# Adding the returned expert rows of the last four batches on TensorE, in the PSUM accumulation of the shared expert

**Profiler page.** The page is one execution under the profiler, slowest core; times in us unless marked ns, Lnnn a source line. Parts: engine busy times, 40 slices in busy tenths (PEclk is TensorE's granted clock), DMA queues, the critical chain, the costliest instruction groups (busy, mean ns, idle before and its releaser), DMA issues.

```text
span 462.1 us, 8601 instructions
## 1 busy us (share of the span) xinstructions
PE 403.5 (87%) x2294; PEld 288.3 (62%) x2294; DVE 398.6 (86%) x1430; ACT 262.1 (57%) x568; POOL 295.3 (64%) x309
## 2 busy tenths in 40 slices
PE   2788998899898886979999998999999999999940
PEld 1567777777777776635545556677776677755420
DVE  4666999999889998659999997998889888999987
ACT  3558888777777784345545554555554556544310
POOL 4000577777777777767777777777765556675960
PEclk9999999999999998589999999999999999999975
DMA  7990127322222227823756668787666765118985
GB/s 225 307 194 25 54 75 174 94 76 76 77 72 74 75 76 232 274 71 89 229 166 183 195 177 265 266 263 249 201 177 209 250 205 184 34 54 311 384 244 159
DMA packets 61457, 77.93 MB, mean 169 GB/s; under 512 B 8928, under 2 KB 42592, under 8 KB 61408
## 3 DMA queue, kind: packets, MB, share of 16 engines
q1 hardware_dynamic: 52960, 59.92, 43.8%
q0 software_dynamic: 8448, 17.45, 11.2%
HBM read 50.45 MB, written 26.72 MB: 167 GB/s over the span
## 4 chain that ended last, share of the span: by engine, by line
PE 45%; DVE 41%; issue 6%; ACT 3%; DMA 2%; SPq 2%; DVEq 0%; ACTq 0%
PE bank L1118 20%; PE bank L1141 8%; PE bank L1113 7%; DVE acc L620 3%; PE bank L982 3%; DVE stats L571 3%; DVE act L770 2%; DVE a_all L609 2%; DVE r_idx L647 2%; DVE stats L564 2%; DVE mv L576 2%; DVE lin L762 2%; DVE lin L759 2%; DVE gate_act L749 1%; DVE arena L603 1%
## 5 line engine op out<-in xcount | busy, mean ns | idle before, releaser
L908 POOL DMA_INDIRECT disp<-ynb_all,slot x128 | 127.8, 998 | 84.5 <-DVE slot L679 48.4
L914 POOL DMA_INDIRECT res<-o_sb,ids_of x136 | 137.4, 1010 | 60.0 <-issue 39.6
L1118 PE MATMUL bank<-xT,wt 128*128 128x512 f32 x160 | 80.1, 622 | 4.3 <-issue 2.8
L1118 PE MATMUL bank<-ynT,shared_w 128*128 128x512 f32 x128 | 58.7, 593 | 0.0
L1118 PEld LDWEIGHTS bank<-xT,wt 128*128 128x128 f32 x160 | 28.1, 199 | 26.4 <-issue 21.2
L510 ACT ACTIVATE glu<-gate_act 128x512 f32<-128x512 f32 x50 | 31.4, 628 | 21.6 <-DVE gate_act L752 21.5
L770 DVE SCALAR_TENSOR_TENSOR act<-lin,glu 128x512 f32<-128x512 f32 x50 | 39.7, 794 | 1.7
L1118 PEld LDWEIGHTS bank<-ynT,shared_w 128*128 128x128 f32 x128 | 22.6, 191 | 19.6 <-issue 18.6
L504 ACT ACTIVATE xT<-bank 128x512 f32<-128x512 f32 x34 | 20.3, 597 | 19.2 <-PE bank L982 19.0
L982 PEld LDWEIGHTS bank<-ident,xg_all 128*128 128x128 f32 x136 | 17.5, 145 | 16.8 <-issue 16.8
L1061 PE MATMUL bank<-arena 128*128 128x128 f32 x192 | 27.4, 280 | 0.0
(11 more groups left out here) (209 smaller groups left out, 981.7 us busy)
## 6 DMA issues: line engine op xcount, KB each, us to landing
wt<-wpack SPq DMA_DIRECT2D x20, 386.0 KB, 4.1
arena<-wpack SPq DMA_DIRECT2D x20, 386.0 KB, 4.1
xg_all<-disp SPq DMA_DIRECT2D x25, 260.0 KB, 3.9
ynb_all<-wpack SPq DMA_DIRECT2D x16, 386.0 KB
acc<-in_x SPq DMA_DIRECT2D x16, 256.0 KB, 5.6
ynb_all<-ynb_all SPq DMA_DIRECT2D x16, 256.0 KB, 2.7
arena<-res SPq DMA_DIRECT2D x8, 512.0 KB, 6.1
xg_all<-res SPq DMA_DIRECT2D x8, 512.0 KB, 6.3
```

The costliest lines, as they stand in the source:

```text
L908: pool.indirect_dma_start(out=disp, out_offset=bass.IndirectOffsetOnAxis(ap=slot[:, n, k, c:c + 1], axis=0), in_=ynb[b][:, k, c], in_offse ...
L914: pool.indirect_dma_start(out=res, out_offset=bass.IndirectOffsetOnAxis(ap=ids_of[:, j % 16, c:c + 1], axis=0), in_=o_sb[j % NO][:, c], in ...
L1118: pe.matmul(bank[k][:], w[:, k * P:(k + 1) * P], x, start=True, stop=True).then_inc(up_mm, 1)
```

**Old kernel.**

- median of three executions: 462.68 us
- the profiled execution, its own time: 463.93 us
- its span in the profile: 462.1 us
- TensorE busy: 403.5 us (87%)
- VectorE busy: 398.6 us (86%)
- GpSimd busy: 295.3 us (64%)
- granted TensorE clock, 430 to 440 us: 1.00
- granted TensorE clock, 440 to 450 us: 0.73
- the eight down products of a shared unit, at 436 us: 1.06 us
- the same products of the last unit, at 447.5 us: 1.91 us
- median from issue to landing of a store of `out`: 4.2 us

**Task.**

```python
logits = xt @ gate_w.T
scores = softmax(logits)
idx = top_k(scores + gate_b, 2)[1]
weights = take_along_axis(scores, idx)
cw = sum(one_hot(idx, 8) * weights[..., None], axis=1)
h1 = einsum('td,efd->etf', xt, w1) + b1[:, None, :]
h3 = einsum('td,efd->etf', xt, w3) + b3[:, None, :]
a = swiglu(h1 * h3)
y = einsum('etf,edf->etd', a, w2) + b2[:, None, :]
routed = einsum('te,etd->td', cw, y)
sh = swiglu((xt @ sw1.T + sb1) * (xt @ sw3.T + sb3))
shared = sh @ sw2.T + sb2
x = x + (routed + shared)
```

**Patch.** The last four batches (12 to 15) no longer pass through VectorE's additions. Their returned rows are loaded into four new `back` buffers that lie in the memory of the `o_sb` tiles, right behind the loads of batches 0 to 3 and ahead of those of batches 4 to 7. In the shared unit of such a batch, TensorE multiplies each of the two returned row sets by the identity, into the same PSUM bank in which the down products accumulate. The existing copy of that bank to the residual then holds everything. The wait for `act_ready` in `down` moves behind the bias product, and behind these new products, for all units.

```diff
-EARLY = 9
+EARLY, BY_PE = 9, 12
...
-        o_sb = [sb(f"o_sb{i}", [P, CH, D]) for i in range(NO)]
+        o_all = sb("o_all", [P, NO, CH, D])
+        o_sb = [o_all[:, i] for i in range(NO)]
+
+        o_flat = o_all[:].rearrange("p j c d -> p (j c d)")
+        back += [o_flat[:, 2 * i * TOK:2 * (i + 1) * TOK].rearrange("p (c k d) -> p c k d", k=TOP_K, d=D) for i in range(NB - BY_PE)]
...
             def wait_out(n):
                 if n < EARLY:
                     sp.wait_ge(early_out, n + 1)
+                elif n < BY_PE:
+                    sp.wait_ge(late_out, n - EARLY + 1)
                 else:
-                    sp.wait_ge(late_out, n - EARLY + 1)
+                    sp.wait_ge(rows_done, unit_of_batch(n) + 1)
 
             def results_in(n):
-                if n >= 8:
+                if 8 <= n < BY_PE:
                     wait_out(n - 8)
-                sp.dma_start(back[n % 8][:], res_b[n]).then_inc(back_in[n % 8], 16)
+                i = n % 8 if n < BY_PE else 8 + n - BY_PE
+                sp.dma_start(back[i], res_b[n]).then_inc(back_in[i], 16)
...
-            for n in range(8):
+            for n in range(4):
+                results_in(n)
+            for n in range(BY_PE, NB):
+                results_in(n)
+            for n in range(4, 8):
                 results_in(n)
             for n in range(NB):
                 wait_out(n)
-                if n + 8 < NB:
+                if n + 8 < BY_PE:
                     results_in(n + 8)
                 sp.dma_start(out_b[n], x_chunks(n)).then_inc(stored, 16)
...
-            for n in range(EARLY, NB):
+            for n in range(EARLY, BY_PE):
                 add_choice(n, 0)
                 add_choice(n, 1)
...
             def down(u):
                 kind, i = units[u]
                 r = u % 2
-                pe.wait_ge(act_ready, u + 1)
                 if u >= 2:
                     pe.wait_ge(rows_done, u - 1)
                 if kind == "s":
                     bias_rows(bank[4 + r][:].rearrange("p (c d) -> p c d", d=D), R_SB2)
+                    if i >= BY_PE:
+
+                        pe.wait_ge(back_in[8 + i - BY_PE], 16)
+                        for k in range(TOP_K):
+                            pe.matmul(bank[4 + r][:].rearrange("p (c d) -> p c d", d=D), ident[:], back[8 + i - BY_PE][:, :, k], start=False, stop=False)
+                pe.wait_ge(act_ready, u + 1)
```

More of the change, by code:

```diff
@@ L233, in block_kernel @@
         scattered = [sem(f"scattered{i}") for i in range(NO)]
-        back_in = [sem(f"back_in{i}") for i in range(8)]
+        back_in = [sem(f"back_in{i}") for i in range(8 + NB - BY_PE)]
         left_ready = sem("left_ready")
@@ L783, in take_rows @@
                     dve.tensor_copy(ids_of[:, r % 16], xg[r % 8][:, :, D])
-                    dve.tensor_tensor(o_sb[r % NO][:], got, b2, ALU.add).then_inc(biased, 1)
+                    dve.tensor_tensor(o_sb[r % NO], got, b2, ALU.add).then_inc(biased, 1)
                     dve.wait_ge(biased, r + 1)
-                    dve.tensor_tensor(o_sb[r % NO][:], o_sb[r % NO][:], xg[r % 8][:, :, D + 1:].to_broadcast([P, CH, D]),
+                    dve.tensor_tensor(o_sb[r % NO], o_sb[r % NO], xg[r % 8][:, :, D + 1:].to_broadcast([P, CH, D]),
                                       ALU.mult).then_inc(rows_done, 1)
```

**Estimate beforehand.** VectorE alone was taken to bound the kernel's end. 5.4 plus 0.5 us saved, 3.5 or so returned by the stores' queue, made 2.4 us less: 460.2 us, from 458.0 to 461.9.

**Outcome.** Faster: a run takes 0.6% less time than it did.

The changed kernel takes 459.69 us (median of six executions, 459.16 to 460.00), against 462.26 us for the kernel before on the same chip. The ratio is 0.994, with a 95% interval of 0.9923 to 0.9957: faster by 0.6%.

A forecast was written before the change was run, and what follows sets the result against it.

The forecast's parts named there:

- the last link: Last down products at the kernel's end: TensorE's clock stays up, they take about 1.1, not 1.91 us; 0.5 us counted.
- The additions: After VectorE's last unit, eight of fourteen additions are taken out: 5.4 us, all on the path that ends the kernel.
- The stores' queue: After VectorE's end, five stores wait instead of one: 4.8 us plus 1.7 us landing, returning 3.5 us or so.
- The products hidden behind VectorE: In four units, identity products cost TensorE 1.8 us each; it falls behind 0.8 us a unit, catching up by the last activation.
- The loads: Twelve loads are in time: batch 12 lands near 426, product due near 430; GpSimd gets batch 4 near 431, wanted 432.
- The strongest rival: Twelve loads land together near 433, TensorE stalls some 4 us at batch 12, end at 464 us; chance of slower 0.07.

**Why the prediction was right, and where its terms were off.**

**The main cause.** VectorE worked alone at the end of the kernel: fourteen additions in a row after its last unit, 9.4 us. The change takes eight of them away, 5.3 us, and 3.8 us of this come back, because five stores now leave together behind the last addition. In the two traces the last link, the way from VectorE's last activation over the down products to the copy of their bank, is 1.2 us shorter as well. That makes 2.7 us in the traces from the last activation on, 2.2 us counted from an earlier unit, and 2.57 us in the medians (459.69 against 462.26 us).

**The additions: right.** The eight were put at 5.4 us, all of it on the path that sets the end. The six that stay take 4.06 us, the fourteen took 9.4.

**The stores' queue: right in mechanism and size.** The claim was that batches finished long before would wait for their turn, since the stores leave in the order of the batches, that 1.31 MB at about 273 GB/s take 4.8 us with 1.7 us for the landing, and that this costs 3.5 us or so. The tail behind the last addition is 6.44 us, for 2.67 before, at 281 GB/s in its full part: 3.8 us back. The 3.5 us was a slip in the sum, since its own parts, 4.8 and 1.7 less the 2.7 us of the tail before, give 3.8. The proof is the kernel in which the stores of batches 12 to 15 leave ahead of those of 9 to 11 and nothing else differs: its tail is 2.8 us and it takes 455.73 us.

**The products hidden behind VectorE: right.** The two identity products of a unit were put at 1.8 us, more than TensorE's idle 1.00 us, with TensorE catching up before the last activation. They take 1.88 us. The down products start 1.3, 1.8 and 2.3 us behind the ends of their activations in the first three of the four units (430.04 against 428.76 us in the first, 442.57 against 440.22 in the third), and right behind it in the last (446.00 against 445.95), where no up products are left to make. With the products left out the kernel takes 459.69 us, the same median within a microsecond or so of noise, and with them and without them VectorE starts a unit every 5.7 us. In the last unit they are hidden because the wait for the activation stands behind them: with that wait put back first the kernel takes 461.22 us, and the last link is 1.84 us longer.

**The mis-sized term: the last link, put at 0.5 us.** The prediction expected the clock to stay up and counted 0.5 us for it, though its own figures, 1.91 less 1.1 us, gave 0.8. From the start of the last activation to its copy it went from 4.04 to 2.88 us, so it gave 1.16 us. Of this, 0.75 us goes with the clock: TensorE idled 4.4 us before the last bias product and made its last down products in 1.91 us; now it makes the bias and identity products in that time, idles 0.44 us, and takes 1.16 us. The granted clock of the stretch from 440 to 450 us is 1.00 instead of 0.73, which is the 2.4 GHz level throughout instead of a part at 1.2 GHz. The other 0.41 us is the bias product, which stood on this link (447.08 to 447.49 us) and now runs ahead of the activation; the prediction left it out. The share of the clock is also seen from the other side: without the identity products the down products take 2.04 us again, at a granted clock of 0.69 in that stretch. The medians of the kernel with and without these products, both 459.69 us, don't confirm that this 1.16 us reached the kernel's time, and neither does the kernel before with nothing changed but the order of the wait: the bias product left the last link there, and the kernel took 462.27 us against 462.35. The Trainium skill, "TensorE: Matmul & The Clock Gate", section "What's actually happening", says that "the default state is throttled, and activity releases the throttle"; by that rule added work on an idle TensorE can be worth having. The traces agree, with down products of 1.16 us in the changed kernel and 2.04 us without the added products.

**The loads: right.** Twelve loads ahead of their use instead of eight were said to be in time, and they were. The product of batch 12 started at 428.33 us with no idle time ahead of it, and GpSimd took up batch 4 at 431.27 us, right behind its work on batch 3. At batch 4 the margin may be thin: in the kernel with the stores reordered, GpSimd began it 0.14 us after it had ended batch 3. The strongest rival, a stall of some 4 us at batch 12, didn't come.

In the traces from the last activation on, the errors were small and worked against each other: the saving at the last link was put 0.66 us too low, and the cost of the stores' queue 0.3 us too low. The forecast gain was 2.4 us and the measured one 2.57. That 460.2 us came so near to 459.69 is partly luck, because the forecast started from 462.68 us, the median of three executions of the kernel before, and with three more beside the changed kernel that median is 462.26.

**What to carry to other kernels.**

When work is taken off the last engine, ask what had been running beside that work. Here the last stores were spread out by VectorE's additions, two to a batch and 1.35 us for both. With fewer additions they had to queue, which cost 3.8 of the 5.3 us, until the stores left in the order in which the batches were finished. A product with the identity that accumulates into a bank that is copied anyway cost nothing that these runs can tell where TensorE waited, if the wait that it hides behind stood after it in the program. And compare the ends of two traces from a common event near the end, since what lies before it shifts by a microsecond or so from run to run. Then try a second, earlier event: in the kernel with only the wait moved, the last link was 1.2 us shorter and the units before it had lost as much.

**What the runs showed of the hardware.**

Idle time of TensorE had a price beyond itself. After 4.4 us of it the same eight down products took 1.91 us, after 1.00 us of it 1.06 us, and with 0.44 us of it, directly ahead of them, 1.16 us. Without the identity products they took 2.04 us after 3.40 us of it. The granted clock of the stretch from 447 to 449.5 us, in which the 1.91 us fall, is 0.50, the 1.2 GHz level.

In the changed kernel SyncE was held up while it issued transfers. A load took 3.68 us to issue, where most take 0.3 to 0.5 us a piece, and the load and the store ahead of it took 1.11 and 1.23 us:

```profile
422.57 0.32 SPq L402 DMA_DIRECT2D arena<-res  x1
...
425.67 1.11 SPq L402 DMA_DIRECT2D arena<-res  x1
426.82 1.23 SPq L416 DMA_DIRECT2D out<-acc  x1
428.29 3.68 SPq L402 DMA_DIRECT2D arena<-res  x1
```

The three other kernels with twelve loads have such an issue too, of 3.80 to 3.82 us. In the kernel before each issue of such a load took 0.32 us at this place, with four loads fewer under way. It looks as if the queue takes only so much at a time, but no run isolates this. What this load brings is needed much later, by additions after 447 us.

VectorE's activation of a shared unit takes 1.64 us while GpSimd adds, in the kernel before and after, against 0.69 us in the unit just before GpSimd starts its additions (417.84 us in the kernel before). In the kernel with only the wait moved, the last activation began after GpSimd's last addition had ended, and it took 0.69 us too. In these units VectorE is busy 9.8 of 10 us and TensorE waits for it, and so there was room for the products. The Trainium skill, "SBUF — State Buffer", section "Who interferes with whom", says that a VectorE instruction with two SBUF inputs contends with a GpSimd instruction that reads SBUF. The rows fit that rule, 1.64 us beside GpSimd's additions and 0.69 us before and after them; no run here took the additions away.
